# A DLRM tower: the order of two tiles, copied ids, the place of one second layer, and dots in three steps

## The diff under test

`SEQ` takes groups of tiles 0 and 1 one to one at the start instead of two to one, and tiles 2 and 3 have `GX` second instead of eighth. The spread ids of the three looked-up tables are copied to SBUF (into `looked_up`) by ScalarE, and the one-hots are built from that copy. The split of the small tables and weights, the one-hots and the lookups are spread over other turns. The dots of tiles 0 to 2 are made in three steps, of 11, 11 and 10 of the 32 offsets, in three turns instead of two. The second layer of tile 2 moves from the loop to behind the last dots, and `HELD` falls from 11 to 10.

```diff
@@ -27,13 +27,13 @@
 
 
 
-SEQ = tuple(x for i in range(GX // 2) for x in ((0, 2 * i), (0, 2 * i + 1), (1, i)))
-SEQ = SEQ[:-1] + ((0, GX), SEQ[-1]) + tuple((1, g) for g in (4, 5, GX, 6, 7))
-SEQ += tuple((t, g) for t in (2, 3) for g in (0, 1, 2, 3, 4, 5, 6, GX, 7))
+SEQ = ((0, 0), (1, 0), (0, 1), (1, 1), (0, 2), (0, 3), (1, 2), (0, 4), (0, 5), (0, 6), (1, 3), (0, 7), (0, GX),
+       (1, 4), (1, 5), (1, GX), (1, 6), (1, 7))
+SEQ += tuple((t, g) for t in (2, 3) for g in (0, GX, 1, 2, 3, 4, 5, 6, 7))
 FIRST = tuple(min(n for n in range(N) if SEQ[n][0] == t) for t in range(T))
 LAST = tuple(max(n for n in range(N) if SEQ[n][0] == t) for t in range(T))
 GATHERS = tuple(n for n in range(N) if SEQ[n][1] != GX)
-HELD = 11
+HELD = 10
 FIRST_HALF = 1
 BETWEEN = 3
 BLOCKS = ((0, 11), (11, 18), (18, 23), (23, 27))
@@ -44,19 +44,20 @@
 NA = NW + 2
 QUAD = 32
 HALF = QUAD // 2
+THIRDS = ((0, 11), (11, 22), (22, QUAD))
 ETI = P * F + QUAD - F
 
 
 
 W0 = NA - 2 * GF
 HOT0 = W0 - HOT_SLOTS // 2
-SPLITS = (("t", 0), ("t", 1), ("t", 2), ("w", 0), ("w", 1), ("w", 2))
-AT_START = len(SPLITS)
-TURNS = ((0, AT_START),)
-for n_ in range((NA - 3) // 2):
-    more = (("w", 3 + 2 * n_), ("w", 4 + 2 * n_)) + ((("t", 3 + n_ // 2),) if n_ in (0, 2, 4) else ())
+SPLITS, TURNS = (), ()
+for n_ in range(NA // 2):
+    more = (("t", 0), ("t", 1), ("w", 0), ("w", 1), ("w", 2), ("t", 2)) if n_ == 0 else (("w", 1 + 2 * n_), ("w", 2 + 2 * n_))
+    more += (("t", 2 + n_ // 2),) if n_ in (2, 4, 6) else ()
+    TURNS += ((len(SPLITS), len(SPLITS) + len(more)),)
     SPLITS += more
-    TURNS += ((TURNS[-1][1], TURNS[-1][1] + len(more)),)
+HI_AT_START, LO_AT_START = 5, 2
 assert sorted(SPLITS) == [("t", i) for i in range(2 * GF)] + [("w", i) for i in range(NA)]
 DONE = {x: i + 1 for i, x in enumerate(SPLITS)}
 assert all(e * (e - a) + r <= P for (a, e), r in zip(BLOCKS, ROW0))
@@ -66,17 +67,12 @@
 
 
 
-    return min(GF * max(n, 1), GF * N - HELD)
+    return min(GF * max(n, min(n + 1, 2)), GF * N - HELD)
 
 
 def built(n):
 
-    return min(VC + VC // 2 + 2 * (n + 1), CHUNKS)
-
-
-def looked(n):
-
-    return VC if n < 0 else min(VC + VC // 2 + 2 * n, CHUNKS)
+    return min(VC + 2 * (n + 1), CHUNKS)
 
 
 def build(nc, ids, ids_t, tables, w1_emb, w1_rest, w2, b2, w3, dense_t, scratch, out):
@@ -128,12 +124,13 @@
         h1_ps = [bank(f"h1_ps{i}") for i in range(2)]
         h2_ps = bank("h2_ps")
         look_ps = (dot_ps[0], dot_ps[1], dot_ps[0])
-        id_ps = (h2_ps, h1_ps[1], h2_ps)
+        id_ps = (h2_ps, h1_ps[0], h1_ps[1])
 
         ids_loaded = sem("ids_loaded")
         look_ids_loaded = sem("look_ids_loaded")
         look_ids_ready = sem("look_ids_ready")
         ids_spread = sem("ids_spread")
+        ids_copied = sem("ids_copied")
         rows_numbered = sem("rows_numbered")
         ones_built = sem("ones_built")
         ones_used = sem("ones_used")
@@ -175,7 +172,7 @@
 
         def w_turn(n):
 
-            return range(*TURNS[n + 1]) if n + 1 < len(TURNS) else range(0)
+            return range(*TURNS[n]) if n < len(TURNS) else range(0)
 
         def split_home(i, of):
             kind, k = SPLITS[i]
@@ -306,6 +303,7 @@
                 nc.scalar.activation(split_home(i, w_hi), raw_home(i), ACT.Copy).then_inc(w_hi_ready, 1)
 
             def copy_lookup(c):
+
                 act.wait_ge(ones_used, VC * (c + 1))
                 nc.scalar.activation(looked_up[:, c, :], look_ps[c][:], ACT.Copy).then_inc(lookup_copied, 1)
 
@@ -328,15 +326,25 @@
                                          h1t_ps(t, h), ACT.Copy).then_inc(h1t_hi_ready, 1)
 
             nc.scalar.dma_start(ids_int, ids_t[GX * GF:F, :]).then_inc(look_ids_loaded, 16)
-            for w in w_turn(-1):
+            def copy_ids(c):
+                act.wait_ge(ids_spread, c + 1)
+                nc.scalar.activation(looked_up[:, c, :], id_ps[c][:], ACT.Copy).then_inc(ids_copied, 1)
+
+            copy_ids(0)
+            split_w_hi(0)
+            split_w_hi(1)
+            copy_ids(1)
+            copy_ids(2)
+            for w in range(2, HI_AT_START):
                 split_w_hi(w)
             for n in range(N):
                 sample_major(n)
                 split_hi(n)
                 for w in w_turn(n):
-                    split_w_hi(w)
-                if n == 0 or looked(n - 1) % VC == 0 and looked(n - 2) < looked(n - 1):
-                    copy_lookup(looked(n - 1) // VC - 1)
+                    if w >= HI_AT_START:
+                        split_w_hi(w)
+                if n in (1, 5, 9):
+                    copy_lookup(n // 4)
                 if after(n, 6) is not None:
                     finish_h1(after(n, 6))
                 if after(n, 7) is not None:
@@ -377,10 +385,10 @@
 
                 c, k = divmod(q, VC)
                 if k == 0:
-                    dve.wait_ge(ids_spread, c + 1)
+                    dve.wait_ge(ids_copied, c + 1)
                 if q >= HOT_SLOTS:
                     dve.wait_ge(ones_used, q - HOT_SLOTS + 1)
-                nc.vector.tensor_scalar(out=ones(q), in0=id_ps[c][:], scalar1=table_row[:, k:k + 1],
+                nc.vector.tensor_scalar(out=ones(q), in0=looked_up[:, c, :], scalar1=table_row[:, k:k + 1],
                                         scalar2=None, op0=ALU.is_equal).then_inc(ones_built, 1)
 
             def copy_dots(t):
@@ -433,26 +441,28 @@
             dve.wait_ge(look_ids_loaded, 16)
             nc.vector.tensor_copy(ids_float, ids_int).then_inc(look_ids_ready, 1)
             dve.wait_ge(rows_numbered, 1)
-            for half in range(3):
+            for half in range(LO_AT_START):
                 for q in range(half * VC // 2, (half + 1) * VC // 2):
                     build_ones(q)
                 split_w_lo(half)
             for n in range(N):
                 split(n)
-                for w in w_turn(n) if n else range(3, w_turn(0)[-1] + 1):
-                    split_w_lo(w)
+                for w in w_turn(n):
+                    if w >= LO_AT_START:
+                        split_w_lo(w)
                 for q in range(built(n - 1), built(n)):
                     build_ones(q)
-                if after(n, 2) is not None:
-                    copy_dots(after(n, 2))
+                if after(n, 3) is not None:
+                    copy_dots(after(n, 3))
                 if after(n, 5) is not None:
                     split_z(after(n, 5), 0)
                     split_z(after(n, 5), 1)
                 if after(n, 7) is not None:
                     split_h1t_lo(after(n, 7))
-                if after(n, 9) is not None:
+                if after(n, 9) in range(T - 2):
                     finish(after(n, 9))
             copy_dots(T - 1)
+            finish(T - 2)
             split_z(T - 1, 0)
             split_z(T - 1, 1)
             split_h1t_lo(T - 1)
@@ -500,29 +510,29 @@
                     pe.wait_ge(w_lo_ready, DONE["w", g * GF + c])
                 if n == FIRST[t] and c == 0 and t > 1:
                     pe.wait_ge(h1_ready, 2 * (t - 1))
-                if n == FIRST[1] and c == 0:
-                    pe.wait_ge(ones_built, 2 * VC)
                 for m in range(3):
                     last = product(t, m, emb_hi[:, n % SPLIT_SLOTS, c, :], emb_lo[:, n % SPLIT_SLOTS, c, :],
                                    g * GF + c, n == FIRST[t] and c == 0, False)
                 last.then_inc(feature_summed, 1)
 
-            def interact(t, h):
-
-                if h == 0:
+            def interact(t, first, end):
+
+                if first == 0:
                     pe.wait_ge(emb_sm_ready, LAST[t] + 1)
-                if t > 0:
-                    pe.wait_ge(dots_copied, 2 * (t - 1) + h + 1)
-                else:
-                    pe.wait_ge(lookup_copied, GF)
-                for i in range(HALF):
+                    if t == 0:
+                        pe.wait_ge(lookup_copied, GF)
+                for k in range(first, end):
+                    h, i = divmod(k, HALF)
+                    if t > 0 and i == 0:
+                        pe.wait_ge(dots_copied, 2 * (t - 1) + h + 1)
                     for j in range(4):
-                        b = (QUAD * j + h * HALF + i) * F
+                        b = (QUAD * j + k) * F
 
                         last = nc.tensor.matmul(dot_ps[h][QUAD * j:QUAD * (j + 1), i * F:(i + 1) * F],
                                                 emb_sm[:, t % SM_SLOTS, b:b + QUAD], emb_sm[:, t % SM_SLOTS, b:b + F],
                                                 start=True, stop=True)
-                last.then_inc(dots_done, 1)
+                    if i == HALF - 1:
+                        last.then_inc(dots_done, 1)
 
             def sum_pairs_and_dense(t):
                 if t == 0:
@@ -573,43 +583,39 @@
                         look_up(q, low)
 
             pe.wait_ge(look_ids_ready, 2)
-            spread_ids(0)
-            spread_ids(1)
+            for c in range(GF):
+                spread_ids(c)
```

(24 more changed lines are left out.)

## The program it belongs to

```python
e = jnp.stack([tbl_0[ids[:, 0]], ..., tbl_26[ids[:, 26]]], axis=1)      # 512 x 27 x 128
interactions = jnp.einsum('bfd,bgd->bfg', e, e)
z = jnp.concatenate([e.reshape(B, -1), interactions[:, triu_i, triu_j]], axis=1)   # 27*128 + 351
h = jnp.concatenate([z, dense_ctx], axis=1)                             # 3823 columns
h = jnp.maximum(h @ W_top1 + b_top1, 0.0)                               # 512
h = jnp.maximum(h @ W_top2 + b_top2, 0.0)                               # 256
y = h @ W_top3
```

## The kernel as it stood

| | before |
|---|---|
| median of 3 runs | 158.21 us (158.17 to 158.51) |
| profiled execution | 157.72 us, span 155.8 us |
| granted clock, mean of the span | 0.989 |
| TensorE busy | 139.2 us (89%) |
| VectorE busy | 78.0 us (50%) |
| ScalarE busy | 61.8 us (40%) |
| GpSimd busy | 95.4 us (61%) |

### Its profile

One profiled execution on the slowest core, in us unless ns is written; L12 is line 12 of the kernel. 1 busy time (PEld: TensorE's weight loads), 2 busy tenths in 40 slices (PEclk: granted clock), 3 DMA queues, 4 the chain that ended last, 5 costly groups with the idle time before them and its releaser, 6 DMA issues.

```text
span 155.8 us, 3824 instructions
## 1 busy us (share of the span) xinstructions
PE 139.2 (89%) x1609; PEld 108.6 (70%) x1609; DVE 78.0 (50%) x148; ACT 61.8 (40%) x132; POOL 95.4 (61%) x103
## 2 busy tenths in 40 slices
PE   2699569998999999899999999999999995999672
PEld 1476347766888876688877888898778884878351
DVE  4999499889567856445114434133133324320312
ACT  3453356664597844542320332344104407200030
POOL 3777777777778877777777777777777740000000
PEclk9999968999999999999999999999999999999999
DMA  4855787768578885362112652121125610004300
GB/s 106 289 117 174 246 273 194 250 197 260 176 218 266 265 266 173 98 163 71 53 55 55 181 99 53 56 60 53 55 55 149 132 53 0 4 4 126 52 4 1
DMA packets 19911, 19.86 MB, mean 127 GB/s; under 512 B 10735, under 2 KB 13619, under 8 KB 19894
## 3 DMA queue, kind: packets, MB, share of 16 engines
q1 hardware_dynamic: 15566, 13.01, 28.1%
q0 software_dynamic: 3072, 6.30, 14.8%
q10 hardware_dynamic: 1256, 0.31, 0.9%
HBM read 17.83 MB, written 1.77 MB: 126 GB/s over the span
## 4 chain that ended last, share of the span: by engine, by line
PE 77%; DVE 9%; DMA 7%; ACT 4%; issue 2%; ACTq 0%; DVEq 0%
PE h_ps L491 48%; PE dot_ps L522 8%; PE dot_ps L481 7%; PE tr_ps L469 6%; PE h_ps L555 4%; DVE w_lo L373 3%; DMA w_raw<-tbl_dram 3%; DMA z<-scratch_dram 2%; DVE w_hi L383 2%; DMA scratch_dram<-dots 2%; DVE emb_lo L368 1%; ACT emb_sm L293 1%; DMA looked_up<-ids_t_dram 1%; PE h_ps L487 1%; ACT emb_hi L298 1%
## 5 line engine op out<-in xcount | busy, mean ns | idle before, releaser
L277 POOL DMA_INDIRECT rows<-tbl_dram,idx x96 | 94.6, 985 | 30.7 <-issue 28.4
L491 PE MATMUL h_ps<-w_hi,emb_hi 128*128 128x512 f32 x108 | 44.9, 416 | 0.3 <-DVE w_lo L373 0.3
L491 PE MATMUL h_ps<-w_hi,emb_lo 128*128 128x512 f32 x108 | 42.6, 395 | 0.0
L491 PE MATMUL h_ps<-w_lo,emb_hi 128*128 128x512 f32 x108 | 42.3, 392 | 0.0
L368 DVE TENSOR_TENSOR emb_lo<-tr_ps,emb_hi 128x384 fp32r<-128x384 f32 x32 | 17.8, 556 | 44.9 <-ACT emb_hi L298 44.8
L293 ACT ACTIVATE emb_sm<-tr_ps 128x384 f32<-128x384 f32 x32 | 17.9, 559 | 48.6 <-PE tr_ps L469 48.6
L373 DVE TENSOR_TENSOR w_lo<-w_raw,w_hi 128x512 fp32r<-128x512 f32 x39 | 25.4, 690 | 2.2 <-ACT w_hi L306 2.2
L306 ACT ACTIVATE w_hi<-w_raw 128x512 fp32r<-128x512 f32 x39 | 22.8, 632 | 8.1 <-DMA w_raw<-tbl_dram 5.3
L491 PEld LDWEIGHTS h_ps<-w_hi,emb_lo 128*128 128x128 f32 x108 | 20.3, 188 | 5.0 <-issue 0.4
L491 PEld LDWEIGHTS h_ps<-w_hi,emb_hi 128*128 128x128 f32 x108 | 20.3, 188 | 4.1 <-DVE emb_lo L368 0.7
L491 PEld LDWEIGHTS h_ps<-w_lo,emb_hi 128*128 128x128 f32 x108 | 20.4, 189 | 3.4
(11 more groups left out here) (53 smaller groups left out, 105.4 us busy)
## 6 DMA issues: line engine op xcount, KB each, us to landing
w_raw<-w_emb_dram SPq DMA_DIRECT2D x27, 256.0 KB, 3.0
w_raw<-tbl_dram SPq DMA_DIRECT2D x6, 256.0 KB, 3.5
rows<-tbl_dram,idx POOLq DMA_INDIRECT x96, 2.7
w_raw<-w_rest_dram SPq DMA_DIRECT2D x4, 256.0 KB, 3.0
scratch_dram<-dots SPq DMA_DIRECT2D x4, 176.0 KB, 2.6
w_raw<-w_dram SPq DMA_DIRECT2D x2, 256.0 KB, 3.8
scratch_dram<-dots SPq DMA_DIRECT2D x3, 112.0 KB, 2.8
scratch_dram<-dots SPq DMA_DIRECT2D x4, 80.0 KB, 2.5
```

Of the source, the lines that this page charges most:

```text
L277: nc.gpsimd.indirect_dma_start(out=rows[:, i % ROW_SLOTS, c, :], out_offset=None, in_=tables[f][:, :], in_offset=bass.IndirectOffsetOnAxis ...
L491: return nc.tensor.matmul(h1_ps[t % 2][:], lo if m == 2 else hi, (w_lo if m == 1 else w_hi)[:, w, :], start=start and m == 0, stop=stop an ...
```

## On the chip

New time over old: 1.0134, so slower.

The changed kernel is slower: 160.77 us (160.24 to 161.16, 4 runs) against 158.36 us, a ratio of 1.0134 with a 95% interval of 1.0091 to 1.0177.

What follows compares the result with a forecast made beforehand. TensorE was taken as the limit at the end, with gathers capping the start's gain: 2.1 us (end) + 1.6 us (start) - 0.4 us (three-step dots) = 3.3 us faster, so 154.9 us, range 153.3 to 157.3.

Steps and rivals of the forecast that it cites:

- the gathers don't move: At the start: 96 gathers stay at 122.6 us, 3.87 us a group, rows landing 2.7 us after issue.
- relief for VectorE: At the start: building one-hots from SBUF should relieve VectorE; no separate size given, counted within the start's 1.6 us.
- The bound: Eleventh group there at about 47.2 us, transposed at 49.6 us before the change, so the start gives at most 2.4 us.
- The strongest way to a slower time: Start gives nothing, weights or gathers late under new order; pairs wait 1.5 us per tile: about 160.5 us; slower 0.08.
- The start: TensorE loses 4.8 us to three one-hot waits; alternating tiles and SBUF one-hots were to gain 1.6 us.
- The end: Layer 2 of tile 2 goes behind the last dots, one feature moves ahead: 2.1 us gained.
- The 0.5 us taken off for ScalarE's queue: At the end: last transposes still queue behind ScalarE, so 2.7 us less about 0.5 us.
- Dots in three steps: Before the pairs need z: three groups, 7.2 us, against about 8.1 us of travel; 0.4 us charged for tiles 0 and 2.

## Review

### Why the prediction was wrong

The prediction was 154.9 us, 3.3 us faster; the kernel became 1.3% slower, about 2.1 us of 158.4.

**The main cause is the one-hots built from the copied ids.** The fast one-source operation on SBUF takes about 0.44 us where the one from PSUM took 0.70, and with it GpSimd no longer issues its gathers at pace: the first 35 issues took 38.35 us, not 35.15, with single ones of 1.78 and 2.16 us where most take 0.94. The 36th gather was issued at 52.21 us, not 49.08, and TensorE waited 1.8 us for its rows. Three runs show it. The copied ids alone in the kernel before gave a ratio of 1.0127 (1.0092 to 1.0162). The change with the ids left in PSUM gave 0.9951 (0.9894 to 1.0008). The change with the ids still copied, but with a slower two-input operation for the one-hots, gave 0.9960 (0.9903 to 1.0017). The last one rules out the copies on ScalarE and the mere reading of SBUF: it has both. The Trainium skill, page "SBUF — State Buffer", section "Who interferes with whom", says that a one-source VectorE operation in a mode with two SBUF ports, when it comes first, fully blocks GpSimd from the pair that the two engines share, while an operation of two tensors has no such mode but, with both inputs in SBUF, contends with GpSimd's reads. The traces agree on the first part: 23 of the 96 issues took over 1.0 us in the changed kernel and 26 with the copied ids alone, against 13 before and 11 with the two-input one-hots. That it is the ports, no run here shows; the runs show the cost of the fast form.

**The step that failed: "the gathers don't move".** The prediction took their pace from the kernel before (3.87 us a group), let rows land 2.7 us after issue, and concluded from the eleventh group that at most 2.4 us could come of the start. But the pace hung on what VectorE does at the same time. The faster one-hots were counted as relief for VectorE, which they were (72.0 us busy, not 78.0), and their price on another engine was left out.

The bound was too wide even at the old pace, since 2.7 us is the median landing. In the kernel before, the twelfth group's last gather was issued at 49.08 us, its rows landed at 52.91, 3.8 us later, and TensorE transposed them at 53.86: the gathers were within 1.0 us of holding TensorE up already. And the new order wants the twelfth group one turn earlier, ahead of the looked-up group and not behind it. The strongest way to a slower time did name late gathers, but by the new order, not by the one-hots.

**The start: 1.6 us forecast as a gain, about 3 us lost.** The prediction let the one-to-one order remove waits for one-hots. In the changed kernel they became others of 2.3 and 2.6 us, and the chain that ended last ran through GpSimd alone from 3.2 to 52.2 us: as long as the gathers came that late, TensorE could only have waited longer for them. At the fifteenth transposes, with the same matmuls done, the kernel before stands at 68.13 us (68.73 where only its second layer was moved), the changed kernel at 71.46, with ids left in PSUM at 69.60 and with two-input one-hots at 69.45. So about 2 us of the loss go with the fast one-hots, and about 1 us (0.7 to 1.5) is lost without them, although with two-input one-hots the 36th gather came at 49.05 us, as before. With the order of before put back the ratio was 1.0098 (1.0055 to 1.0142), not to be told from the change, and TensorE waited 3.6 us for rows. With the look-ups put back to early turns it was 1.0194 (1.0124 to 1.0264), and TensorE waited 6.1 us for rows in the first 60 us.

The granted clock also fell after two of these waits in the profiled execution. These are windows of the changed kernel (start:end, length, busy us and count of TensorE, its weight loads, VectorE, ScalarE, GpSimd, then TensorE's granted clock, DMA share, GB/s):

```profile
14.00:17.70 3.70, 3.65 (x9) 2.89 (x10) 2.60 (x5) 0.00 (x0) 2.81 (x3) 0.55 0.81 243
19.80:22.00 2.20, 2.20 (x10) 1.76 (x11) 2.05 (x4) 0.88 (x2) 1.59 (x3) 1.00 0.40 69
23.80:26.30 2.50, 0.00 (x0) 0.00 (x0) 2.50 (x6) 2.50 (x7) 1.89 (x3) 1.00 0.33 71
27.30:31.00 3.70, 3.70 (x11) 2.77 (x11) 1.82 (x4) 0.00 (x0) 3.09 (x3) 0.54 0.88 290
```

After 2.3 us without work the nine products of the first group ran at a granted clock of 0.55, close to the lower of the two levels, 1.2 and 2.4 GHz, and took 3.65 us; the next nine, at 1.00, took 2.2 us. This doesn't explain the loss: the kernel with two-input one-hots, which has waits of 2.3 and 2.8 us there, had a granted clock of 1.00 throughout its profile, the kernel with ids in PSUM 0.59 from 27 to 31 us, and their ratios are alike, 0.9960 and 0.9951.

**The end: right, a little too large.** The prediction gave 2.1 us for moving layer 2 of tile 2 behind the last dots. Alone in the kernel before it gave a ratio of 0.9891 (0.9852 to 0.9929), about 1.7 us. The 0.5 us taken off for ScalarE's queue was too little: the last dots then waited 1.2 us for the sample-major copy. The mechanism was right: the time from the last dots' copy to the end stayed at 16.2 us, though the second layer had moved into it.

**Dots in three steps: 0.4 us charged, about 1.2 us of waits seen.** The steps leave less time before the pairs, the products of a tile's dots, need their operand z back from memory. In the changed kernel one set of pairs waits 0.4 us for z, and the first products of tile 2 wait 0.8 us for tile 0's h1, which the prediction missed. That second wait was gone with the order of before, so it needs the new order; whether it also needs the steps is open, since the steps alone were not tried.

**What stays open.** Without the fast one-hots the change stands at 0.995 to 0.996, with intervals that take in 1, while its end alone is worth 0.989. So order, turns and three steps together cost some 0.6%, within intervals of about 0.5% on each side; which of them, no run here tells. The traces show this much: with ids in PSUM and with two-input one-hots gathers still stand in the chain that ended last, up to ones issued at 58.28 and 57.20 us, so the gathers still set the pace of the start.

### What to carry to other kernels

Before an operand is moved so that an engine's instruction gets faster, look which engine's work beside it gets longer and whether that engine paces anything: here 6 us less of VectorE's time cost 3.1 us of delay in the 36th gather. A rate read from the trace, like 3.87 us a group, is a constant only while its neighbours' instructions stay what they are, and a bound needs the landing of the very transfer that is waited for (3.8 us here), not the median (2.7 us). And where the chain runs through one engine for a third of the span, repairs elsewhere in that stretch can give nothing until that engine's pace is mended.

### What was not expected of the hardware

The issue of one indirect gather of 128 rows went from 0.94 us to at most 2.16 us in the changed kernel, while VectorE ran two weight splits and two fast one-hots; the first ten gathers alone lost 1.2 us (the tenth was issued at 16.27 us, before at 15.06). Even without fast one-hots some issues are long: up to 1.44 us in the kernel before, 1.49 with ids in PSUM. All of those over 1.0 us, but for the first gather's, fall beside VectorE operations with two SBUF inputs, and with two-input one-hots the second gather took 1.25 us. The third gather with ids in PSUM took 1.49 us beside a weight split begun at 6.28 us, as long as the changed kernel's third beside the split at 5.90 us, so that one is no sign of the fast one-hots. Whether two-input operations cause such issues was not tried.
